# The second layer of a mixture of experts: product turned round, operands split in two

### What is the reference?

```python
E, K, DF = 8, 2, 512
logits = xn @ gate_w_moe + gate_b_moe
tw, ti = jax.lax.top_k(logits, K)
tw = jax.nn.softmax(tw, axis=-1)
onehot = (ti[..., None] == jnp.arange(E)).astype(tw.dtype)
wdense = jnp.sum(tw[..., None] * onehot, axis=2)
h = gelu(jnp.einsum('bsd,edf->besf', xn, w1) + b1[None, :, None, :])
eo = jnp.einsum('besf,efd->besd', h, w2) + b2[None, :, None, :]
moe = jnp.einsum('besd,bse->bsd', eo, wdense)
nonabel = moe @ rot
```

### What does the change do?

The second layer's product has `w2` as the stationary side and 512 tokens as the moving side, so that its result has features in partitions. GpSimd rounds the hidden values and splits `w2`; VectorE makes the rest of the hidden values; three products of the parts are added in PSUM. Since tokens now lie along the columns, their weights are needed as rows: they go to DRAM once, and for every expert a DMA brings its row to all partitions. VectorE multiplies by that row and adds. The sum is then already transposed, and the transposes with their copies out of PSUM are gone. The bias product is turned round as well. Several semaphores are merged, and GpSimd prepares for the next stage (`memset` of `e_keep`) only after the product of the last expert but one.

```diff
             def down(e, slot, g):
                 if g == 0:
-                    pe.wait_ge(*nth(f"d_w2_loaded{slot}", 8 * (e - slot) + 16))
-                    pe.wait_ge(sem("d_gelu"), 8 * e + 8)
+                    pe.wait_ge(sem("d_w2_split"), 2 * e + 2)
+                pe.wait_ge(sem("d_low"), 8 * e + (7 + g))
                 if not (isinstance(e, int) and e == 0):
                     pe.wait_ge(*nth("d_acc", 2 * e + g + 1))
-                for j in range(TPG):
-                    t = g * TPG + j
-                    for c in range(4):
-                        i = nc.tensor.matmul(bank[4 + g][:, j * P:(j + 1) * P], hidden(slot)[:, c, t * P:(t + 1) * P], w2[:, slot, c, :],
-                                             start=c == 0, stop=c == 3)
+                for c in range(4):
+                    for n, (w, a) in enumerate(((0, 0), (0, 1), (1, 0))):
+                        i = nc.tensor.matmul(bank[4 + g][:, :], w2_part(slot, w)[:, c, :].bitcast(fp32r), d_hidden(slot, a, c, g).bitcast(fp32r),
+                                             start=c == 0 and n == 0, stop=c == 3 and n == 2)
                 i.then_inc(sem("d_down"), 1)
...
+            def round_hidden(e, slot):
+                for n in range(8):
+                    c, g = n // GROUPS, n % GROUPS
+                    wait_alone(gp, "d_gelu", 8 * e + (n + 1))
+                    nc.gpsimd.tensor_copy(d_hidden(slot, 0, c, g).bitcast(fp32r), hidden(slot)[:, c, g * GW:(g + 1) * GW]).then_inc(sem("d_high"), 1)
+            def split_w2(e, slot):
+                wait_alone(gp, f"d_w2_loaded{slot}", 8 * (e - slot) + 16)
+                nc.gpsimd.tensor_copy(w2_part(slot, 0).bitcast(fp32r), w2[:, slot, :, :]).then_inc(sem("d_w2_split"), 1)
+                gp.wait_ge(sem("d_w2_split"), 2 * e + 1)
+                nc.gpsimd.tensor_tensor(w2_part(slot, 1).bitcast(fp32r), w2[:, slot, :, :], w2_part(slot, 0), ALU.subtract).then_inc(sem("d_w2_split"), 1)
+            def pool_expert(e, slot, more):
+                round_hidden(e, slot)
+                split_w2(e, slot)
+                if more:
+                    pool_split_w1(gp, "d", e + 2, slot)
...
+            def hidden_rest(e, slot):
+                for n in range(8):
+                    c, g = n // GROUPS, n % GROUPS
+                    v.wait_ge(sem("d_high"), 8 * e + (n + 1))
+                    nc.vector.tensor_tensor(d_hidden(slot, 1, c, g).bitcast(fp32r), hidden(slot)[:, c, g * GW:(g + 1) * GW], d_hidden(slot, 0, c, g),
+                                            ALU.subtract).then_inc(sem("d_low"), 1)
+            def add_weighted(e, slot, g):
+                wait_alone(v, f"d_rows_loaded{slot}", 8 * (e - slot) + 16)
+                v.wait_ge(*nth("d_down", 2 * e + (g + 1)))
+                nc.vector.tensor_tensor(weighted(g), bank[4 + g][:, :], gx(token_rows[slot], g), ALU.mult).then_inc(sem("d_weighted"), 1)
+                v.wait_ge(sem("d_weighted"), 2 * e + (g - 1))
+                v.wait_ge(*nth("d_acc", 2 * e + (g + 1)))
+                nc.vector.tensor_tensor(gx(moeT, g), gx(moeT, g), weighted(g), ALU.add).then_inc(sem("d_acc"), 1)
...
             with v.Fori(1, NE // 2) as pair_of_experts:
                 e = 2 * pair_of_experts
...
-                dve_accumulate(v, "d", e - 1)
-                dve_accumulate(v, "d", e)
+                hidden_rest(e, 0)
+                for g in range(GROUPS):
+                    add_weighted(e - 1, 1, g)
+                hidden_rest(e + 1, 1)
+                for g in range(GROUPS):
+                    add_weighted(e, 0, g)
...
             for g in range(GROUPS):
                 pe.wait_ge(*nth("d_acc", 2 * NE + g + 1))
-                for j in range(TPG):
-                    i = nc.tensor.transpose(bank[3 - g][:, j * P:(j + 1) * P], moe[:, g * TPG + j, :], ident[:, :])
-                i.then_inc(sem("d_moeT_p"), 1)
...
+            def load_token_rows(e):
+                sp.dma_start(token_rows[e % 2], token_weights[e:e + 1, :].broadcast_to([P, TOKENS])).then_inc(sem(f"d_rows_loaded{e % 2}"), 16)
...
+            sp.wait_ge(sem("d_w_tokenT"), GROUPS)
+            sp.dma_start(token_weights, w_tokenT).then_inc(sem("d_weights_stored"), 16)
+            sp.wait_ge(sem("d_weights_stored"), 16)
+            for e in range(2):
+                load_token_rows(e)
+            for e in range(2, NE):
+                sp.wait_ge(*nth("d_down", 2 * (e - 1)))
+                sp.dma_start(w2[:, e % 2, :, :], w2_d(e)).then_inc(sem(f"d_w2_loaded{e % 2}"), 16)
+                sp.wait_ge(*nth("d_acc", 2 * e if e > 2 else 2))
+                load_token_rows(e)
+                if e + 2 < NE:
+                    sp.wait_ge(*nth("d_w1_split", 2 * (e + 1)))
+                    sp.dma_start(w1[:, e % 2, :], w1_d(e + 2)).then_inc(sem(f"d_w1_loaded{e % 2}"), 16)
```

More of the change, by code:

```diff
@@ L31, in perceiver, with rounded_in @@
     with ctx:
+        home = {}
         def sb(name, shape, dt=fp32):
+            home[name] = (nc.sbuf_base + 31) // 32 * 32
             return ctx.enter_context(nc.sbuf_tensor(name, shape, dt))
+        def rounded_in(name, n):
+            return nc.alloc_sbuf_tensor_at(name + "_rounded", [P, n], fp32, offset=home[name])
         sems = {}
@@ L59, in perceiver @@
             "normed": {st: GROUPS for st in "df"},
-            "x_high": {st: GROUPS for st in "dg"}, "x_split": {st: GROUPS for st in "dg"}, "w1_high": {st: NE for st in "dg"}, "w1_split": {st: NE for st in "dg"},
+            "x_split": {st: 2 * GROUPS for st in "dg"}, "w1_split": {st: 2 * NE for st in "dg"},
             "up": {"d": 8 * NE, "g": 4 * NE}, "down": {st: GROUPS * NE for st in "dg"}, "acc": {st: GROUPS * (NE + 1) for st in "dg"},
@@ L164, in perceiver @@
         w_token = sb("w_token", [P, NE, TILES])
-        w_tokenT = r6[0:NE, 3 * TOKENS:4 * TOKENS]
+        w_tokenT = r6[0:NE, BPT * NK:BPT * NK + TOKENS]
+        token_weights = nc.dram_tensor("token_weights", [NE, TOKENS], fp32).ap()
+        token_rows = [r1[:, 4 * TOKENS:5 * TOKENS], r6[:, 3 * TOKENS:4 * TOKENS]]
+        hidden_high = [[rounded_in("r1", 4 * TOKENS)[:, c * TOKENS:(c + 1) * TOKENS] for c in range(4)],
+                       [rounded_in(name, TOKENS) for name in ("qT", "kT", "res", "hT")]]
+        hidden_low = [rounded_in(name, 4 * TOKENS)[:, :].rearrange("p (c n) -> p c n", c=4) for name in ("r3", "r4")]
+        w2_high = [rounded_in(name, DF)[:, :].rearrange("p (c d) -> p c d", c=4) for name in ("w_a", "w_bT")]
+        w2_low = rounded_in("w2", 2 * DF)[:, :].rearrange("p (s c d) -> p s c d", s=2, c=4)
         causal_r = parts[:, 0:512]
@@ L334, in hidden, with d_hidden, w2_part, weighted @@
             return (r3 if slot == 0 else r4)[:, :].rearrange("p (c n) -> p c n", c=4)
+        def d_hidden(slot, part, c, g):
+            return (hidden_high[slot][c] if part == 0 else hidden_low[slot][:, c, :])[:, g * GW:(g + 1) * GW]
+        def w2_part(slot, part):
+            return w2_high[slot] if part == 0 else w2_low[:, slot, :, :]
+        def weighted(g):
+            return gx(mixed, g).rearrange("p t d -> p (t d)")
         def nonabel_p(g, half):
@@ L433, in load_expert @@
                 sp.dma_start(w2[:, slot, :, :], w2_d(e)).then_inc(sem(f"d_w2_loaded{slot}"), 16)
+            def load_token_rows(e):
+                sp.dma_start(token_rows[e % 2], token_weights[e:e + 1, :].broadcast_to([P, TOKENS])).then_inc(sem(f"d_rows_loaded{e % 2}"), 16)
             load_expert(0, 0)
             load_expert(1, 1)
[L437 to L444, removed]
+            for e in range(2, 4):
+                sp.wait_ge(*nth("d_w1_split", 2 * (e - 1)))
+                sp.dma_start(w1[:, e % 2, :], w1_d(e)).then_inc(sem(f"d_w1_loaded{e % 2}"), 16)
+            sp.wait_ge(sem("d_w_tokenT"), GROUPS)
[11 more added lines that the diff above has]
+                    sp.dma_start(w1[:, e % 2, :], w1_d(e + 2)).then_inc(sem(f"d_w1_loaded{e % 2}"), 16)
             def load_mask(t, slot):
@@ L473, in _ @@
                 for slot in range(2):
-                    sp.wait_ge(*nth("g_w1_split", e + (slot - 1)))
+                    sp.wait_ge(*nth("g_w1_split", 2 * (e + (slot - 1))))
                     load_gated(e + slot, slot)
@@ L553, in pool_split_w1 @@
             wait_alone(gp, ph + f"_w1_loaded{slot}", loads // 2 * (e - slot) + loads)
-            nc.gpsimd.tensor_copy(high.bitcast(fp32r), w).then_inc(sem(ph + "_w1_high"), 1)
-            gp.wait_ge(*nth(ph + "_w1_high", e + 1))
+            nc.gpsimd.tensor_copy(high.bitcast(fp32r), w).then_inc(sem(ph + "_w1_split"), 1)
+            gp.wait_ge(*nth(ph + "_w1_split", 2 * e + 1))
             nc.gpsimd.tensor_tensor(low.bitcast(fp32r), w, high, ALU.subtract).then_inc(sem(ph + "_w1_split"), 1)
@@ L642, in _ @@
                 pool_rstd(gp, "d", g, 2)
+            def round_hidden(e, slot):
[13 more added lines that the diff above has]
+                    pool_split_w1(gp, "d", e + 2, slot)
+            pool_expert(0, 0, True)
```

(81 more changed lines are left out.)

### Where does the old version spend its time?

The page is one execution under the profiler, slowest core; times in us unless marked ns, Lnnn a source line. Parts: engine busy times, 40 slices in busy tenths (PEclk is TensorE's granted clock), DMA queues, the critical chain, the costliest instruction groups (busy, mean ns, idle before and its releaser), DMA issues.

```text
span 556.7 us, 13228 instructions
## 1 busy us (share of the span) xinstructions
PE 476.5 (86%) x4798; PEld 379.2 (68%) x4798; DVE 328.3 (59%) x1153; ACT 267.7 (48%) x708; POOL 195.2 (35%) x305
## 2 busy tenths in 40 slices
PE   4996694999999996699999999855877497999996
PEld 4863583899999996366666766543576376788885
DVE  4376666522122215579888889874394657655555
ACT  2563643444344432277777788726736180322220
POOL 4684752131111130355655565420453301112110
PEclk9999797798999999789999999987899697899999
DMA  9924000000111120011100130000000000012111
GB/s 242 275 61 132 23 2 2 1 26 13 39 38 38 38 94 2 0 40 40 41 30 11 38 96 1 2 1 0 1 3 22 1 0 1 1 29 57 28 38 38
DMA packets 30960, 21.50 MB, mean 39 GB/s; under 512 B 3824, under 2 KB 28864, under 8 KB 30912
## 3 DMA queue, kind: packets, MB, share of 16 engines
q1 hardware_dynamic: 30080, 20.47, 13.2%
q10 hardware_dynamic: 832, 0.39, 0.3%
HBM read 20.33 MB, written 0.52 MB: 37 GB/s over the span
## 4 chain that ended last, share of the span: by engine, by line
PE 58%; DVE 15%; issue 9%; POOL 9%; ACT 7%; DMA 1%; POOLq 0%; SPq 0%; DVEq 0%
PE bank L352 15%; PE bank L1095 10%; PE bank L1370 5%; POOL rstd L490 2%; ACT r L1513 2%; POOL r L662 2%; PE bank L1211 2%; PE bank L784 2%; DVE h L744 2%; ACT r L1547 2%; DVE r L818 1%; PE bank L1182 1%; DVE head_max L817 1%; DVE r L1784 1%; PE bank L954 1%
## 5 line engine op out<-in xcount | busy, mean ns | idle before, releaser
L352 PE MATMUL bank<-parts 128*128 128x512 f32 x384 | 100.3, 416 | 1.5 <-DVE r L1904 1.1
L352 PEld LDWEIGHTS bank<-parts 128*128 128x128 f32 x384 | 74.8, 201 | 20.8 <-DVE r L1904 4.8
L898 DVE SCALAR_TENSOR_TENSOR kT<-bank,w_token,kT 128x128 f32<-128x128 f32 x120 | 33.9, 344 | 62.8 <-PE bank L1095 52.6
L1477 ACT ACTIVATE r<-bank,b_now 128x512 f32<-128x512 f32 x64 | 43.3, 690 | 47.4 <-PE bank L352 47.3
L1513 ACT ACTIVATE r<-r,e_min 128x257 f32<-128x257 f32 x128 | 63.3, 498 | 4.8 <-DVE e_min L1784 4.6
L1095 PE MATMUL bank<-w,r 128*128 128x128 f32 x512 | 58.6, 275 | 0.0
L1095 PEld LDWEIGHTS bank<-w,r 128*128 128x128 f32 x512 | 58.1, 192 | 0.3
L554 POOL CAST parts<-w 128x512 fp32r<-128x512 f32 x16 | 9.8, 612 | 109.9 <-DMA w<-in_L_ffn_w 48.9
L1784 DVE CUSTOM_DVE_ANT_0 r<-bank,r 128x257 f32<-128x257 f32 x128 | 46.9, 421 | 2.1 <-PE bank L1198 1.0
L490 POOL TENSOR_TENSOR rstd<-var_eps,minus_half 128x4 f32<-128x4 f32 (+1 forms) x14 | 17.1, 1223 | 85.6 <-DVE var_eps L731 67.5
L1589 ACT ACTIVATE r<-bank 128x512 f32<-128x512 f32 x32 | 19.2, 599 | 50.8 <-PE bank L352 50.8
(11 more groups left out here) (330 smaller groups left out, 998.8 us busy)
## 6 DMA issues: line engine op xcount, KB each, us to landing
r<-in_mask_Bx1x1xS_ik SPq DMA_DIRECT2D x8, 514.0 KB, 3.8
r<-in_ctx SPq DMA_DIRECT2D x8, 512.0 KB, 7.1
w<-in_L_ffn_w SPq DMA_DIRECT2D x16, 256.0 KB, 2.9
r<-in_mask_BxSxS_ik SPq DMA_DIRECT2D x2, 514.0 KB, 6.5
w<-in_L_ffn_W SPq DMA_DIRECT2D x8, 128.0 KB, 2.3
w<-in_L_ffn_V SPq DMA_DIRECT2D x8, 128.0 KB, 2.3
w<-in_L_ffn_W_out SPq DMA_DIRECT2D x8, 128.0 KB, 2.1
x<-in_x SPq DMA_DIRECT2D x1, 512.0 KB, 5.1
```

The lines of the kernel that those rows point to most:

```text
L352: i = nc.tensor.matmul(out, w1_part(slot, w)[:, cols_].bitcast(fp32r), gx(x_part(a), g).bitcast(fp32r), start=n == 0, stop=n == 2)
L898: i = nc.vector.scalar_tensor_tensor(moe[:, t, :], bank[4 + g][:, j * P:(j + 1) * P], w_token[:, :, :].rearrange("p e t -> p (e t)")[:, ba ...
L1477: nc.scalar.activation(hidden(slot)[:, c, g * GW:(g + 1) * GW], bank[n % 4][:, :], ACT.Gelu, bias=b1_now[:, slot, c:c + 1]).then_inc(sem(" ...
```

### What were the times without the change?

| what | before |
|---|---|
| time, median of 3 runs (lowest to highest) | 555.31 us (553.57 to 558.19) |
| the profiled execution: its time, its span | 558.41 us, 556.7 us |
| busy share of the span: TensorE, VectorE, ScalarE, GpSimd | 86%, 59%, 48%, 35% |
| from 145 to 155 us: TensorE, VectorE, ScalarE, GpSimd busy | 10.00, 2.34, 2.94, 1.89 us |
| granted TensorE clock from 145 to 155 us (1 is full speed) | 1.00 |
| granted TensorE clock over the span | 0.928 |

### What was expected?

TensorE was taken as the limit through the mixture: 13.6 us saved on second products, 0.5 to 1.5 us at the end, against about 1 us lost, sum about 14 us, so 541 us, range 537 to 547 us.

### Did it help?

The kernel now needs 1.7% more time.

| what | before | after |
|---|---|---|
| time, median (lowest to highest) | 554.44 us (552.71 to 558.19), 4 runs | 564.51 us (563.77 to 565.11), 4 runs |
| the profiled execution: its time, its span | 558.41 us, 556.7 us | 564.52 us, 562.8 us |
| busy share: TensorE, VectorE, ScalarE, GpSimd | 86%, 59%, 48%, 35% | 83%, 72%, 47%, 48% |
| from the first product of the first layer to the end of the last of the second | 99.2 to 214.0 us: 114.8 us | 99.2 to 219.8 us: 120.6 us |

The change made the kernel slower: the ratio is 1.0172, with a 95% interval of 1.0132 to 1.0211. The mixture took 5.8 us more in the profile, where 13.6 us less was forecast. The profiled execution of the kernel before took 558.41 us, 4 us over its median, so the two profiles lie 6.1 us apart and the medians 10.1 us.

What follows compares the result with a forecast made beforehand.

Steps and rivals of the forecast that it cites:

- TensorE's share: Second product of each expert, split into three: 7.15 us falls to 5.45 us, 13.6 us off over eight experts.
- The two small terms: About 1 us lost where the first expert's rest is late; 0.5 to 1.5 us won at the end without transposes' copy.
- The step that failed: In the mixture, added work hides behind TensorE: for two experts GpSimd needs 17.4 us, VectorE 16.6 us, ScalarE 11.0 us.
- the forecast's 21.8 us: TensorE's time for two experts in the mixture after the change, instead of 25.2 us.
- The slack: Order of work in the mixture: the rest of one expert is made while another expert's products run.
- The rival: VectorE and GpSimd slow each other; GpSimd at double time needs 34.8 us per two experts, near 594 us; slower: 0.05.

### Why was the prediction wrong?

The main cause: VectorE and GpSimd hold each other up when a VectorE operation has both operands in SBUF while a GpSimd operation reads SBUF, and the change put 64 such operations of VectorE beside 64 such roundings of GpSimd. With one operand of 48 of these subtractions taken from PSUM, and their number and size and GpSimd's work kept, each took 0.68 instead of 1.09 us, and the kernel took 550.0 instead of 564.5 us. So 14.5 us, more than the whole loss of 10 us, hung on that one operand.

- **TensorE's share was right.** The forecast said that the second product would fall from 7.15 to 5.45 us for each expert, 13.6 us over eight. With VectorE's rests left out the products took 5.5 us each, the mixture's products ran 100.0 us instead of 114.8 us, and the kernel took 541.7 us, where 541 us had been forecast for the change itself. That so close a match came out is partly luck: eight products of 5.51 us give 13.1 us, and 1.65 us that no term held come from one first-layer product, the one behind the bias product. Without the rests it took 5.68 us at a granted clock of 1.00, and 7.33 us at 0.77 in the only trace of the kernel before. The two small terms, 1 us lost at the first expert and 0.5 to 1.5 us won at the end, measured 1.0 and 0.2 us.
- **The step that failed** was that the added work hides behind TensorE, with "16 subtractions and eight operations on sums at 0.69 us, 16.6 us" for VectorE. That price came from a row of an operation that ran while GpSimd was idle. Beside GpSimd's roundings and splits the 64 subtractions took 67.7 us in all (33.2 + 10.5 + 8.8 + 8.4 + 6.8 by buffer), 1.06 us each; at that price and 0.89 us for an addition two experts need 17.0 + 3.6 + 2.7 = 23.3 us, and 23.9 us with a copy of 0.56 us. TensorE needs 23.3 us with its squarings, which the forecast's 21.8 us left out (a pair of experts from 151.30 to 174.60 us of the kernel without rests). The slack was gone, and what VectorE was late by at the start was never made up: TensorE waited 3.0 us before the first squaring, 5.4 us at expert 2 and 4.6 us at the last expert. To the lateness at expert 2 the eight reductions of two SBUF tiles add, which stand in VectorE's order ahead of that expert's rests: 6.5 us instead of 2.2 us, a growth that the forecast did not hold either.
- **The waits cost twice.** After the two longest the granted clock was lower: 0.68 in the stretch from 145 to 155 us, where it was 1.00 before the change, and 0.75 from 205 to 215 us. The product behind the wait of 5.4 us took 7.95 instead of 5.5 us, and half of the last product, behind the wait of 4.6 us, 5.46 instead of 2.77 us, 5.1 us in all. Behind the wait of 3.0 us the clock stayed at 1.00. The 14.2 us that TensorE waited for VectorE and these 5.1 us are nearly all of the 20.6 us by which the mixture after the change (120.6 us) exceeds the one without rests (100.0 us).
- **The rival was named, with the wrong engine and a low chance.** The prediction gave "VectorE and GpSimd, now busy together, slow each other" as the strongest way to the other side, with 594 us, and 0.05 for slower. It took GpSimd, at double time, as the one that would set the pace; it was VectorE, at 1.6 times. The trace before held a sign: VectorE's eight reductions of two SBUF tiles (line 1722) took 283 ns in the median, but 687 ns for the one that met a GpSimd rounding at 126.5 us.
- **What is left lies in part at the start.** With the subtractions of experts 2 to 7 undisturbed, the kernel still took 8.3 us more than with no subtraction at all (550.0 against 541.7 us). In their traces the mixture took 105.5 against 100.0 us. There the rests of experts 0 and 1, still 0.96 to 1.10 us in the mean of each buffer, stand in VectorE's order ahead of the first additions, on which the first squaring waits (3.1 us). How much of it is contention and how much order was not separated. The other part of the 8.3 us lies behind the mixture, in stages that these edits leave alone, and is not explained: from the last product to the end, the six traces of this case differ between 339.6 and 345.3 us.
- **Turning the product round cost nothing that shows.** Turned round but not split, with weights through DRAM, row loads and two additions, the kernel took 553.6 us, the same as before (ratio 0.9987, 0.9952 to 1.0021), and TensorE waited for nothing within the mixture.

The Trainium skill has the rule, in "SBUF — State Buffer", section "Who interferes with whom": a VectorE instruction with two SBUF inputs contends with a GpSimd instruction that reads SBUF, as its second input comes through a read interface that the two share, and one with at most one SBUF input, outside the two-port performance modes, does not. This case's trace agrees: 1.09 us with two SBUF operands against 0.68 us with one. The same page, in "SBUF: two separate sides", says that whoever starts first has the pair for the whole instruction and the other fully blocks. Here the two advanced by one operation each in about 1.02 us, less than the 1.29 us of both recorded durations (0.61 + 0.68) in a row, so the recorded durations overlap in part; for sizing, the measurement decides.

### What carries over to other kernels?

Price work that is to hide on VectorE and GpSimd at the duration it has when both are busy: for each VectorE operation count its operands in SBUF, and if there are two, look for what GpSimd reads at that time. A duration taken from a row in which the other engine was idle is a lower bound: here a sum of 16.6 us, a quarter under TensorE's 21.8 us, became 23.9 us. When the two must work together, see whether one VectorE operand can lie in PSUM, or one side go to ScalarE. Here the first brought back 14.5 us, in a kernel that left out the true rest, and the second 7.6 us. Look at the first and last round by themselves: with the roundings on ScalarE, TensorE still waited 3.6 and 3.2 us there.

### What did the runs show of the hardware?

- Two engines that hold each other up both look slow: GpSimd's rounding rose from 0.61 to 1.07 us as VectorE's subtraction rose from 0.68 to 1.09 us. A subtraction that met GpSimd's longer subtraction of weights (1.6 us there, 1.3 us with VectorE quiet) took up to 1.79 us.
- TensorE's waits of 5.4 and 4.6 us were followed by stretches at the lower of its two clock levels: the granted clock was 0.50 (1.2 of 2.4 GHz) from 150.6 to 154.6 us and from 211.3 to 216.0 us, and 1.00 again from 155.5 and from 216.8 us. So the wait of 4.6 us cost 7.3 us here (4.6 us, and 2.7 us in the half product behind it).
- An fp32 product with 512 moving columns took 6.87 us where the same product with 128 moving columns took 7.15 us, at a granted clock of 1.00 in both cases.
